# A two-layer graph network: node maxima worked out inside the attention passes, and the queries of layer 0 spread over 109 groups

## The diff under test

In the second SAGE pass VectorE's loop is written out for 14 iterations (112 groups) and the 200 pairs of tile and head are dealt evenly over the first 109 groups (14 times 8, less 3), in place of two in each of 100 groups; `dve_end` follows two groups behind a tile's last head. In both GAT passes the separate block is gone: its loads are issued by the pass's own SyncE program ahead of the lists, and its VectorE work comes first in the pass's own VectorE program. The buffer `tmp` now stays allocated through the pass. What is computed is the same.

```diff
+SPREAD = FLOOR * Q - 3
+
+
+def heads_at(n):
+
+    first = lambda m: -(-m * T * H0 // SPREAD)
+    return range(first(n), min(first(n + 1), T * H0))
+
+
-def sage(nc, s, c, name, table, total, g, pre, beside):
+def sage(nc, s, c, name, table, total, g, pre, beside, spread=False):
...
+        def spread_loops(eng, body):
+
+            n = eng.value_load(c.loops[0:1, 0:1], min_val=FLOOR - 1, max_val=MAX_ITERS)
+            for i in range(FLOOR):
+                for q in range(Q):
+                    body(i, q, i * Q + q, i == 0)
+            with eng.Fori(FLOOR - 1, n) as j:
+                for q in range(Q):
+                    body(j + 1, q, None, False)
...
             def body(i, q, t, first, ends=True):
-                extra = (lambda u: beside["dve"](ve, t, (q % 4) * 4 + u, q // 4)) if t is not None else (lambda u: None)
+                if spread:
+                    heads = heads_at(t) if t is not None else ()
+                    extra = lambda u: [beside["dve"](ve, w // H0, 2 * (w % H0), 0) for w in heads if (w - heads[0]) * 2 == u]
+                else:
+                    extra = (lambda u: beside["dve"](ve, t, (q % 4) * 4 + u, q // 4)) if t is not None else (lambda u: None)
...
-                if "dve_end" in beside and ends and q % 4 == 1 and not (first and q < 4):
-                    beside["dve_end"](ve, i * 2 + q // 4 - 1, 1 - q // 4)
-            loops(ve, body)
+                if spread and t is not None:
+                    for w in heads_at(t - 2):
+                        if w >= 0 and w % H0 == H0 - 1:
+                            beside["dve_end"](ve, w // H0, w // H0 % 2)
+            (spread_loops if spread else loops)(ve, body)
...
         sage(nc, s, c, "sage2", g.table_y, g.agg, g, dict(dve=dve_pre, pe=pe_pre, act=act_pre),
-             dict(dve=dve_beside, dve_end=dve_end, pe=pe_beside, act=act_beside))
+             dict(dve=dve_beside, dve_end=dve_end, pe=pe_beside, act=act_beside), spread=True)
...
-        att = sb("att", [P, F])
-        with nc.sbuf_tensor(name + "_tmp", [P, UN, F], F32) as tmp, nc.Block() as block:
-            parts = att[:].rearrange("p (h c) -> p h c", h=GAT_HEADS)
-
-            @block.sync
-            def _(sp):
-                for h in range(GAT_HEADS):
-                    sp.dma_start(parts[:, h, 0:C], att_w[h:h + 1, :].to_broadcast([P, C])).then_inc(loaded, 16)
-
-            @block.vector
-            def _(ve):
...
+        att, tmp = sb("att", [P, F]), sb("tmp", [P, UN, F])
+        parts = att[:].rearrange("p (h c) -> p h c", h=GAT_HEADS)
+
+        def first_tops(ve):
+
+            v = nc.vector
...
+            ve.wait_ge(loaded, 16 * GAT_HEADS)
+            v.tensor_scalar(parts[:, :, 0:C], parts[:, :, 0:C], 1.0 - SLOPE, None, ALU.mult).then_inc(init, 1)
+            ve.wait_ge(init, 1)
+            with ve.Fori(0, T // UN) as i:
+                lk = link(ve, init, i, 3, 1)
+                five = lambda b: b[:, bass.ds(i * UN, UN), :]
+                lk(v.tensor_tensor(tmp[:], five(acc), five(nxr), ALU.max))
+                lk(v.tensor_tensor(tmp[:], tmp[:], att[:].unsqueeze(1).to_broadcast([P, UN, F]), ALU.mult))
+                lk(v.tensor_reduce(five(g.top).rearrange("p t h -> p (t h)"), tmp[:].rearrange("p t (h c) -> p (t h) c", c=C + 3), AX, ALU.add))
...
         @block.sync
         def _(sp):
+            for h in range(GAT_HEADS):
+                sp.dma_start(parts[:, h, 0:C], att_w[h:h + 1, :].to_broadcast([P, C])).then_inc(loaded, 16)
             if mixer:
                 mixer.load(sp)
             half_lists(sp, c, g, idx, tno, got, listed, mixed)
...
         @block.vector
         def _(ve):
             v = nc.vector
+            first_tops(ve)
```

More of the change, by code:

```diff
@@ new lines, in gat @@
+        att, tmp = sb("att", [P, F]), sb("tmp", [P, UN, F])
+        parts = att[:].rearrange("p (h c) -> p h c", h=GAT_HEADS)
+        def first_tops(ve):
+            v = nc.vector
+            v.memset(parts[:, :, C:C + 1], 1.0 - SLOPE)
+            v.memset(parts[:, :, C + 1:C + 2], 0.0)
+            v.memset(parts[:, :, C + 2:C + 3], 1.0)
+            v.memset(acc[:, T, :], 0.0)
+            v.memset(nxr[:, T, :], 0.0)
+            v.memset(g.top[:, T, :], 0.0)
+            ve.wait_ge(loaded, 16 * GAT_HEADS)
[7 more added lines that the diff above has]
+                lk(v.tensor_reduce(five(g.top).rearrange("p t h -> p (t h)"), tmp[:].rearrange("p t (h c) -> p (t h) c", c=C + 3), AX, ALU.add))
```

## What the kernel has to compute

```python
def _sage_conv(x, edge_index, w_l, w_r, b):
    nbr_sum = segment_sum(x[src], dst, n)
    nbr_mean = nbr_sum / maximum(deg, 1.0)[:, None]
    return nbr_mean @ w_l.T + x @ w_r.T + b
...
# attention of layer 0, the side of the queries, for each of 8 heads
y = A * einsum('bhni,bhnj,bhije->bhne', qn, qn, kv_mod) + scale ** 2 * Bc * einsum('bhnd,bhde->bhne', qn, kv) + scale ** 4 * Cc * vsum
y_norm, y = (y[..., :1], y[..., 1:])
y = y / y_norm
...
def gatv2_conv(x, src, dst, Wl, Wr, att, b, heads, c_out):
    xl = (x @ Wl).reshape(n, heads, c_out)
    xr = (x @ Wr).reshape(n, heads, c_out)
    e = leaky_relu(xl[src] + xr[dst], NEG_SLOPE)
    logit = einsum('ehc,hc->eh', e, att)
    m = segment_max(logit, dst, n)          # a node's own edge (n, n) is among its edges
    a = exp(logit - m[dst])
    denom = segment_sum(a, dst, n)
    out = segment_sum((a / denom[dst])[:, :, None] * xl[src], dst, n)
    return out.reshape(n, heads * c_out) + b
```

## Where the time went without the edit

| | |
|---|---|
| median of 3 runs | 4449.49 us (4444.69 to 4450.95) |
| profiled execution | 4442.55 us, its span 4440.7 us |
| TensorE matmuls busy | 2613.3 us (59%) |
| VectorE busy | 2202.6 us (50%) |
| GpSimd busy | 2411.5 us (54%) |
| ScalarE busy | 1061.2 us (24%) |
| L1136 and L1144, matmuls of the queries | 261.3 us and 435.2 us |
| L808, gathers of the second SAGE pass (x480) | 492.2 us, 1025 ns each |
| L2071, gathers of the two GAT passes (x480 each) | 482.3 us and 510.8 us |

### One profiled run, no edit

The page is one execution under the profiler, slowest core; times in us unless marked ns, Lnnn a source line. Parts: engine busy times, 40 slices in busy tenths (PEclk is TensorE's granted clock), DMA queues, the critical chain, the costliest instruction groups (busy, mean ns, idle before and its releaser), DMA issues. The chain is left out here.

```text
span 4440.7 us, 61291 instructions
## 1 busy us (share of the span) xinstructions
PE 2613.3 (59%) x12706; PEld 2230.2 (50%) x12706; DVE 2202.6 (50%) x8788; ACT 1061.2 (24%) x3826; POOL 2411.5 (54%) x2443
## 2 busy tenths in 40 slices
PE   0148888239999981718992354653425555532683
PEld 0036666229999981718992243533313343322583
DVE  3457667434444443421225467677447676672122
ACT  0001111002222220101111243443314444430231
POOL 2557777747666664041111577677447777733223
PEclk9566666575555555859996675565667767665897
DMA  7533333323322333014462222222223333321544
GB/s 186 105 82 99 100 99 98 103 59 92 82 82 81 78 88 72 0 58 154 135 204 87 40 56 49 45 55 52 43 61 97 100 98 100 98 44 46 144 129 138
DMA packets 256631, 392.60 MB, mean 88 GB/s; under 512 B 94092, under 2 KB 172962, under 8 KB 256512
## 3 DMA queue, kind: packets, MB, share of 16 engines
q0 software_dynamic: 104928, 271.85, 24.0%
q1 hardware_dynamic: 88714, 73.40, 5.7%
q10 hardware_dynamic: 62870, 46.17, 4.1%
HBM read 331.09 MB, written 60.12 MB: 88 GB/s over the span
## 5 line engine op out<-in xcount | busy, mean ns | idle before, releaser
L2161 PE MATMUL g_ps<-g_scaled,ident 128*128 128x132 f32 (+1 forms) x1920 | 608.8, 487 | 687.1 <-ACT g_scaled L2147 687.1
L2161 PEld LDWEIGHTS g_ps<-g_scaled,ident 128*128 128x128 f32 x1920 | 450.7, 288 | 860.9 <-ACT g_scaled L2147 603.4
L808 POOL DMA_INDIRECT sage_rows<-table_y,sage_idx x480 | 492.2, 1025 | 254.0 <-issue 138.6
L2071 POOL DMA_INDIRECT g_rows<-table_g,g_idx x480 | 510.8, 1064 | 184.0 <-issue 145.9
L2071 POOL DMA_INDIRECT g_rows<-table_l,g_idx x480 | 482.3, 1005 | 197.6 <-issue 140.8
L808 POOL DMA_INDIRECT sage_rows<-table_x,sage_idx x480 | 488.2, 1017 | 175.0 <-issue 132.2
L2147 ACT ACTIVATE g_scaled<-g_rows,g_weight 128x66 f32<-128x66 f32 (+1 forms) x1920 | 535.1, 361 | 0.2
L1144 PEld LDWEIGHTS qf_y<-mix,qf_featT 128*128 128x128 f32 (+1 forms) x2000 | 448.2, 333 | 0.0
L1144 PE MATMUL qf_y<-mix,qf_featT 128*128 128x33 f32 (+1 forms) x2000 | 435.2, 390 | 0.0
L2088 DVE CUSTOM_DVE_ANT_0 g_junk<-g_mix,g_att 128x67 f32<-128x67 f32 (+1 forms) x1920 | 387.0, 257 | 0.4 <-issue 0.2
L2099 DVE TENSOR_TENSOR g_mix<-g_rows,xr 128x536 f32<-128x536 f32 (+1 forms) x240 | 236.1, 984 | 297.0 <-DMA g_rows<-table_g,g_idx 160.7
(11 more groups left out here) (485 smaller groups left out, 3867.0 us busy)
## 6 DMA issues: line engine op xcount, KB each, us to landing
e_wi<-in_L_ffn_w_dram SPq DMA_DIRECT2D x52, 512.0 KB, 4.6
e_xin<-sorted ACTq DMA_DIRECT2D x116, 129.0 KB, 2.3
e_wo<-in_L_ffn_w_dram SPq DMA_DIRECT2D x26, 512.0 KB, 4.3
e_wi<-in_L_ffn_W_dram SPq DMA_DIRECT2D x17, 512.0 KB
e_wo<-in_L_ffn_W_dram SPq DMA_DIRECT2D x17, 512.0 KB
sorted<-clear_zero ACTq DMA_DIRECT2D x1, 8448.0 KB
sage_rows<-table_x,sage_idx POOLq DMA_INDIRECT x480
sage_rows<-table_y,sage_idx POOLq DMA_INDIRECT x480, 2.8
```

Of the source, the lines that this page charges most:

```text
L808: nc.gpsimd.indirect_dma_start(rows_[:, q % SAGE_RING, u, :], None, table, bass.IndirectOffsetOnAxis(ap=idx[:, q // 4, k:k + 1], axis=0)). ...
L2071: nc.gpsimd.indirect_dma_start(rows_[:, q, u, :], None, table, bass.IndirectOffsetOnAxis(ap=idx[:, q // 4, k:k + 1], axis=0)).then_inc(gat ...
L2161: last = nc.tensor.matmul(ps[k % BANKS][:, 0:W], c.ident[:], scaled[:, k % 2, u, :], start=(u == 0), stop=(u == GROUP - 1))
```

## Expected

TensorE was taken to bound the second SAGE pass while queries run, GpSimd the bare gathering after them and most of both GAT passes. 45 + 19 + 26 = 90 us off 4449 gave 4358 us, range 4336 to 4388 us.

## Measured

Change in run time: -1.6%.

The changed kernel takes 4374.48 us in the median (4370.38 to 4380.96), against 4447.21 us for the kernel before: a ratio of 0.9837 (95%: 0.982 to 0.9854), 72.7 us saved. The two profiled spans are 4440.7 and 4374.0 us, 66.7 us apart.

| stretch | before | after | difference |
|---|---|---|---|
| start to the last add of the second SAGE pass | 1736.9 | 1696.1 | -40.8 |
| from there to the first load of the first GAT pass | 736.1 | 738.1 | +2.0 |
| first GAT pass, first load to first gather | 25.7 | 8.3 | -17.4 |
| first GAT pass, first gather to last gather's end | 649.6 | 646.7 | -2.9 |
| between the two GAT passes | 95.5 | 94.8 | -0.7 |

What follows compares the result with a forecast made beforehand.

Steps and rivals of the forecast that it cites:

- the 90 of the sum: Whole kernel: 45 us in the second SAGE pass plus 19 and 26 us in the GAT passes, off 4449 us.
- 2 us against such losses: Second GAT pass: 28 us saved, less a few us where VectorE catches up, counted as 26 us.
- TensorE stays the limit of the first: Second SAGE pass, while queries run: 4.36 groups need 21 us of GpSimd within a tile's 26 us; queries end unchanged.
- The rival: Second SAGE pass: groups keep 6.5 us, 109 stretch queries by 59 us; about 4463 us; chance of slower 0.02.
- The rival's other half: GAT passes: they give their head start back where VectorE is the limit; part of the rival's about 4463 us.
- 45 us for nine groups: Second SAGE pass: nine groups move from bare gathering under TensorE's part, at 4.9 to 5.1 us each.
- 19 us were predicted: First GAT pass: lists and gathers start at once, not after the first maxima, saving about 19 us.
- 6 us were estimated: First GAT pass: first gather 6 us after the first load, by 0.4 us an issue, five more loads ahead.
- Saved: about 19 and 28 us, less a few us where VectorE has to catch up: Both GAT passes: GpSimd no longer idles during first maxima; eight groups of buffers cover the time VectorE is late.
- 26 us for the second GAT pass: Second GAT pass: its term in the sum, from about 28 us less a few us for VectorE's catching up.

Runs made afterwards that it cites:

- the spread alone: The kernel before with only the queries of the second SAGE pass dealt over 109 groups, GAT passes keeping their own blocks: 4422.59 us, ratio 0.9929.

## Afterwards

### Why the prediction was right in its direction and range, and where its sum failed

**The main cause.** The kernel became faster (4447.2 to 4374.5 us, ratio 0.9837) because about 41 us of bare gathering (gathers with no queries beside them) went under the queries of the second SAGE pass and because GpSimd no longer waits for the first maxima ahead of the two GAT passes (25.7 to 8.3 us, and 33.2 to 4.6 us). It saved 73 us and not the 90 of the sum, 4374 and not 4358 us, because the second GAT pass gave back 24.5 of its 28.6 us: its 480 gathers went from 1064 to 1115 ns each, some 15 us of it because VectorE's loop had moved in the program and was loaded again on every turn (71 packets of code in place of 5), some 8 us because the first gathers run beside the first maxima. The SAGE pass gave another 4 us less than the sum. The prediction had set 2 us against such losses; the time lies in its range of 4336 to 4388 us because the range reached 30 us above the forecast.

**Right: the SAGE pass has two parts, and TensorE stays the limit of the first.** The prediction said that GpSimd has room for 4.36 groups in the 26 us of a tile, so that the queries end at the same moment. They end at 1655.2 us, against 1654.1 us before; TensorE was busy 47.85 of 50 us in both, with 34 gathers beside it in place of 31. The rival, by which the groups keep their pace of 6.5 us and the queries stretch by 59 us, did not come about: the stretch from the pass's first gather to the end of the queries took 662 us before and after, so with 109 groups in it a group took 6.1 us. The rival's other half, that the GAT passes give their head start back where VectorE is the limit, came out in size for the second pass, and by another way: GpSimd never waited for VectorE there, its gathers grew longer.

**Slightly too high: 45 us for nine groups.** The bare stretch went from 82.8 to 40.9 us, so about 41 us. The price of a gather was right (0.95 us and 0.30 us to the next), the count was not: when the queries ended, 60 gathers were left before and 27 after, so 33 had moved and not 36. Of the 80 gathers behind the last group with queries, 20 had been issued by then; of the 44 afterwards, 17. With the spread alone the whole kernel gained just 28.7 us, since that edit also brought the loss told below.

**Right: the first GAT pass.** 19 us were predicted; its first gather came 17.4 us sooner after its first load (8.3 us behind it where 6 us were estimated), and the pass itself took 2.9 us less.

**The step that failed: "Saved: about 19 and 28 us, less a few us where VectorE has to catch up", of which the sum counted 26 us for the second GAT pass.** The 28 us were there (28.6), but that GpSimd would keep its pace behind them was an assumption: it took every gather at the mean of before. The pass keeps about 4 us in the trace. Its loss has two parts.

- *Some 8 us at the start.* The first gathers now run beside the work on the first maxima, and wait for it: 1.98 and 1.22 us instead of 0.95 us. The ten that begin during one of its maxima or multiplications account for 6.9 us. With the maxima moved and nothing else, the first 16 groups took 96.4 us in place of 88.0 us, and the kernel gained 37.6 us of the 46 us (17.4 + 28.6) by which the first gathers moved.
- *Some 15 us through code loading.* The written-out SAGE loop moved VectorE's later code. Its loop of the second GAT pass then loaded code again on every turn of eight groups: 71 packets of 8 KB in place of 5. VectorE stood for 53 us of 500, in which it had stood for 7, and its late mixes held up GpSimd's gathers: groups 17 to 112 took 538.8 us in place of 523.7 us. The cause is shown by moving code alone: 81 idle instructions (increments of a semaphore that nobody waits for) ahead of the loop of the changed kernel brought the packets to 6, the pass from 681.3 to 664.9 us and those groups to 524.5 us; 47 in the kernel before brought them to 69, the pass from 656.8 to 671.6 us, and the time up by 10 us (ratio 1.0023, 1.0012 to 1.0035). 128 idle instructions left the packets at 71, 209 = 81 + 128 did what 81 did (6 packets).

The Trainium skill, on the page "Runtime: NRT & Kernel Launch" in "Instruction fetch mechanics", says that an engine's instruction memory holds two pages, and that a taken branch to a target outside them must fetch code before it goes on. The trace agrees with the stall (3.65 us ahead of the first mix of a turn), but shows packets of 8 KB where the page speaks of blocks of 16 KiB, and a pattern that repeats after 128 idle instructions. By its 512 instructions in 32 KiB, I estimate 64 bytes each, and 128 of them make one such packet.

How VectorE's delay reaches GpSimd, for which no row of the pass has a wait for VectorE, shows in single rows: a gather begun during a mix (VectorE's maximum of the gathered rows and xr) ends 0.82 us after that mix. When a mix began late, at 3522.03 us, the gather of 3522.27 us took 1.82 us; before, one that began near a mix's end took 1.19 us. In all, 127 gathers begun during a mix or during the first maxima had a mean of 1492 ns, against 118 with 1327 ns before, while the others stayed at 978 and 980 ns. With the small copy behind the mix replaced, the mean over all gathers was 1109 ns, so that copy is not what holds them. That the mix holds them is read from these rows; no run with another mix shows it.

The Trainium skill, on the page "SBUF — State Buffer" in "Who interferes with whom", says that VectorE and GpSimd share a pair of ports under an exclusive lock, that a VectorE instruction with two inputs in SBUF contends with a GpSimd instruction that reads SBUF, and that a reduction never contends. The trace agrees, if the issue of a gather, which takes its row numbers from SBUF, counts as such a reading instruction: gathers begun beside the maximum and the multiplication wait, those beside the reduction take 0.95 us. The page also tells of a probe in which an operation on two tensors did not stall a DMA; the gathers here are held, and for this case that decides.

**What stays open.** In the traces code loading costs the second GAT pass 13 to 16 us of the changed kernel; in the times of whole kernels a shift that ends it gave 0.10 to 0.15% (ratio 0.9822 with 81 idle instructions against 0.9837 without, measured apart; 0.984 with 209 against 0.985 with 128). Against the kernel before, that is within the intervals; set side by side, all five times with 209 idle instructions (4369.5 to 4374.15 us) lie below all five with 128 (4374.17 to 4379.23 us), so timed executions do feel it. Most of what is missing went elsewhere in the trace with 209. Its idle instructions took VectorE 20.0 us, and its first input had been waiting for some 7 us when they ended: the stretch between the SAGE pass and the first GAT pass took 744.4 us against 737.5 us. The first GAT pass took 651.2 us against 646.9 us, with 52 code packets in place of 42. By these 7 us I estimate that the same shift without idle instructions would have given the pair 12 us and not 5. What the best placing of all loops would give was not tried.

### What to carry to other kernels

A head start is worth what the engine does with it: ask what the early work will now run beside, and whether the two get in each other's way (here a gather of 0.95 us took up to 2.06 us beside an operation with two inputs in SBUF). Unrolling a loop has a price that falls on other loops of the same engine: look at the instruction queue's packets by stage, before and after, and shift the code by some idle instructions before a change elsewhere is blamed or praised for 10 to 15 us. Such instructions cost time themselves (209 took 20.0 us), so put them where the engine idles for longer than that from there on. When work is moved from a bare stretch under another limit, count what the ring still holds at the boundary (33 gathers moved here, not 36).

### What the runs showed of the hardware that was not expected

- A loop of VectorE can run for 500 us with no code loaded, or load about 5 packets of 8 KB on each turn of about 45 us, according to where it begins; the pattern repeats after 128 instructions (0 and 128: 71 packets in the pass; 81 and 209: 6). Such a turn begins with a stall of up to 4.4 us in the changed kernel.
- A gather issued by GpSimd during a VectorE operation with two inputs in SBUF is held until 0.82 us after that operation's end; 0.95 us then become up to 2.06 us. Begun beside a reduction of 1.52 us it takes 0.95 us (five of five).
- VectorE is not the limit of the pass, and a delay of it still lengthens GpSimd's work with no wait that the profile names: it shows only in the duration of the gathers (1064 to 1115 ns).
- An idle instruction is not free: 81, 128 and 209 increments of a semaphore took VectorE 7.8, 12.2 and 20.0 us, about 0.096 us each.
